# First attention of a two-layer block: norm applied on ScalarE, two tiles per denominator, decay in PSUM, split reciprocals

### Which function is being tuned?

```python
x = x + first_attention(layernorm(x))
x = x + gated_layer(layernorm(x))        # silu(x Wg) * (x Wu), then Wd; 384 hidden, int weights / 127
x = x + second_attention(layernorm(x))   # causal softmax, 16 heads
x = x + experts(layernorm(x))            # 8 experts of 512, gates from a k-th value

def first_attention(x):                  # 16 sequences x 256 tokens x 128 channels, 16 heads of 8
    x_prev = shift_by_one_token(x)
    k = (x * mix_k + x_prev * (1 - mix_k)) @ Wk.T     # v and r likewise
    r = sigmoid(...)
    # per head, ew = exp(-exp(decay)), u = first, carries sa, sb = 0
    # token by token:
    #   eu = exp(u + k);  ek = exp(k)
    #   num = sa + eu * v
    #   den = sb + max(sum_over_head(eu), 1e-6)
    #   sa = ew * sa + ek * v;  sb = ew * sb + sum_over_head(ek);  wkv = num / den
    return (r * wkv) @ Wo.T
```

### Which lines change?

The norm's application becomes `x * rstd + shift` on ScalarE, with the shift made on GpSimd and statistics kept in a ring of four. `eu` is no longer computed: since exp(u + k) is exp(u) exp(k), ScalarE scales the kv product by exp(u), and the head-sum weights hold a second set of columns scaled by exp(u). Denominators and reciprocals are made for two tiles in one operation (64 rows). The reciprocal is split into two fp32r halves stacked on 128 rows, and spread by one product per sequence in that format. The `1 + tanh` is opened on ScalarE and multiplied on GpSimd. Tiles lag by two steps instead of one. The constant decay lies in PSUM. The expert weights are split later, inside the second attention, without the way through DRAM, and the gated layer uses other banks for two of its three product pairs.

```diff
+            row, chans = i * HEADS + h, slice(h * DH, h * DH + DH)
+            out[chans, C_SUM + i * P + row] = 1.0
+            out[chans, C_SUM + i * P + PAIR_ROWS + row] = 1.0
+            for half in range(2):
+                out[half * PAIR_ROWS + row, C_SPREAD + i * P + h * DH:C_SPREAD + i * P + h * DH + DH] = 1.0
     inv = np.float32(10000.0) ** (-np.arange(0, DR, 2, dtype=np.float32) / np.float32(DR))
...
+        def norm12_stats(dve, n):
...
+            dve.tensor_scalar(minus_mean[:, slot, :], moments[:, slot, :, 0], -1.0, None, ALU.mult).then_inc(norm12.centre, 1)
+
+
+        def norm12_rstd(pool, n):
...
+            act.wait_ge(norm12.shift, n + 1)
+            if n >= 2:
+                act.wait_ge(norm12.turned, n - 1)
+            xt = blocks(n % NT)
+            for j in range(TB):
+                act.activation(xn[:, n % 2, j, :], xt[:, j, :], ACT.Identity, bias=shift[:, slot, j:j + 1],
+                               scale=rstd[:, slot, j:j + 1]).then_inc(norm12.ready, 1)
+
+
+        def norm12_turn(pe, n):
...
-            sp.dma_start(cst[:, :], consts).then_inc(consts_in, 16)
+            sp.dma_start(cst[:, 0:C_TABQ], consts[:, 0:C_TABQ]).then_inc(consts_in, 16)
...
             sp.dma_start(int_raw, ints).then_inc(ints_in, 16)
+            sp.dma_start(cst[:, C_TABQ:C_COLS], consts[:, C_TABQ:C_COLS]).then_inc(tables_in, 16)
+
+            sp.wait_ge(f_down, NT)
             sp.dma_start(raw, w1_in).then_inc(raw_in[0], 16)
-
-            for n in range(2 * PIECES):
-                sp.wait_ge(w_split, 2 * n + 2)
-                sp.dma_start(split_dram[n // PIECES * 2:n // PIECES * 2 + 2, :, at_tile(n % PIECES, SPLIT)].rearrange("k p t -> p k t"),
-                             halves[:, n % 2, :, :].bitcast(F32)).then_inc(w_stored[n % 2], 16)
...
-                sp.dma_start(w2h[:, at].bitcast(F32), split_dram[2, :, at]).then_inc(w_in[1][i], 16)
-                sp.dma_start(w2l[:, at].bitcast(F32), split_dram[3, :, at]).then_inc(w_in[1][i], 16)
+            sp.wait_ge(w_low, PIECES)
+            sp.dma_start(raw, w2_in).then_inc(raw_in[1], 16)
...
-                src = raw[:, at_tile(n % PIECES, SPLIT)]
-                hi, lo = halves[:, n % 2, 0, :], halves[:, n % 2, 1, :]
+                at = at_tile(n % PIECES, SPLIT)
+                hi, lo = (w1h, w2h)[n // PIECES][:, at], (w1l, w2l)[n // PIECES][:, at]
                 pool.wait_ge(raw_in[n // PIECES], 16)
-                if n >= 2:
-                    pool.wait_ge(w_stored[n % 2], 16 * (n // 2))
-                pool.tensor_copy(hi, src).then_inc(w_split, 1)
-                pool.wait_ge(w_split, 2 * n + 1)
-                pool.tensor_tensor(lo, src, hi.bitcast(F32), ALU.subtract).then_inc(w_split, 1)
+                pool.tensor_copy(hi, raw[:, at]).then_inc(w_high, 1)
+                pool.wait_ge(w_high, n + 1)
+                pool.tensor_tensor(lo, raw[:, at], hi.bitcast(F32), ALU.subtract).then_inc(w_low, 1)
...
+                if s == 0:
+                    norm12_rstd(pool, 1)
+                    norm12_rstd(pool, 2)
+                elif s % 2 and s < NT:
+                    norm12_rstd(pool, s + 2)
+                    norm12_rstd(pool, s + 3)
...
+            def numerators(t, par):
+                pool.wait_ge(c_sa, t * 2 + 2)
+                pool.wait_ge(act2, t * 2 + 2)
+                if t >= 1:
+                    pool.wait_ge(c_open, t)
+                pool.tensor_tensor(num, first_kv[:, par, :, :], sa[:, par, :, 0:T], ALU.add).then_inc(c_num, 1)
+                pool.wait_ge(c_num, t + 1)
+                if t >= RING:
+                    pool.wait_ge(c_gated, t - RING + 1)
+                pool.tensor_tensor(opened[:, t % RING, :], th1[:, par, :], num.rearrange("p b t -> p (b t)"), ALU.mult).then_inc(c_open, 1)
...
-                        norm_apply(pool, norms[2], s + 1, 1 - par)
+                        norm3_apply(pool, s + 1, 1 - par)
+                    if s >= 1 and u % 2:
+                        split(4 * (s - 1) + u // 2)
...
+                norm12_apply(act, s + 1)
+                if s % 2 == 0 and s >= LAG:
+                    reciprocals_high_part(s // 2 - 1)
                 if s >= 2:
-                    act.wait_ge(c_gated, s - 1)
+                    act.wait_ge(c_kv, s - 1)
+                    act.wait_ge(sums_done, s - 1)
                 act.wait_ge(proj_done, s * 3 + 1)
                 act.activation(ek[:, par, :], ps[:, 1, :], ACT.Exp).then_inc(act1, 1)
-                act.activation(eu[:, par, :], ps[:, 1, :], ACT.Exp, bias=vec[:, V_FIRST:V_FIRST + 1]).then_inc(act1, 1)
-                act.wait_ge(proj_done, s * 3 + 3)
-                act.activation(th[:, par, :], ps[:, 3, :], ACT.Tanh, scale=0.5).then_inc(act1, 1)
                 if s == NT - 1:
                     gated_high_part(0, 0)
                 else:
                     copy_xT(s + 1, 1 - par)
+                act.wait_ge(proj_done, s * 3 + 3)
+                if s >= 1:
+                    act.wait_ge(act2, s * 2 - 1)
+                act.activation(th, ps[:, 3, :], ACT.Tanh, scale=0.5).then_inc(act1, 1)
+                act.wait_ge(act1, s * 2 + 2)
+                if s >= 2:
+                    act.wait_ge(c_open, s - 1)
+                act.activation(th1[:, par, :], th, ACT.Identity, bias=1.0).then_inc(act2, 1)
+                act.wait_ge(c_kv, s + 1)
+                act.activation(first_kv[:, par, :, :], kv[:, par, :, :], ACT.Copy, scale=ew[:, 2:3]).then_inc(act2, 1)
...
+            def reciprocals_high_part(p):
+                act.wait_ge(c_den, p * 3 + 3)
+                if p >= 1:
+                    act.wait_ge(c_spread, 2 * p)
+                act.activation(rec_halves[0:PAIR_ROWS, :], rec, ACT.Copy).then_inc(rec_hi, 1)
...
+                if s + 1 < NT and s >= 0:
+                    norm12_apply(act, NT + s + 1)
...
+            dve.tensor_scalar(hdecay, one, ew[:, 4:5], None, ALU.mult).then_inc(setup, 1)
+            first = cst[:, C_SUM:C_SPREAD].rearrange("p (i r) -> p i r", i=2 * SEQS)[:, :, PAIR_ROWS:P]
+            dve.tensor_scalar(first, first, ew[:, 2:3], None, ALU.mult).then_inc(sums_ready, 1)
...
+            def times_v(t, par):
+                dve.wait_ge(proj_done, t * 3 + 2)
+                dve.wait_ge(act1, t * 2 + 1)
+                if t >= 2:
+                    dve.wait_ge(act2, t * 2 - 2)
+                dve.tensor_tensor(kv[:, par, :, :].rearrange("p b t -> p (b t)"), ps[:, 2, :], ek[:, par, :], ALU.mult).then_inc(c_kv, 1)
+
+
...
+                if t >= 2:
+                    dve.wait_ge(c_num, t - 1)
+                dve.wait_ge(c_kv, t + 1)
                 for b in range(SEQS):
-                    dve.tensor_tensor_scan(sa[:, b, 1:T + 1], decay, kv[:, b * T:(b + 1) * T], 0.0,
+                    dve.tensor_tensor_scan(sa[:, par, b, 1:T + 1], ps[:, 7, 0:T], kv[:, par, b, :], 0.0,
                                            ALU.mult, ALU.add).then_inc(c_sa, 1)
-                dve.wait_ge(c_den, t * 3 + 2)
...
+            def reciprocals(p):
+                dve.wait_ge(sums_done, 2 * p + 2)
+                dve.tensor_tensor_scan(sden[:, 1:T + 1], hdecay[0:PAIR_ROWS, :], ps[0:PAIR_ROWS, 4, 0:T], 0.0, ALU.mult, ALU.add).then_inc(c_den, 1)
+                dve.wait_ge(c_den, p * 3 + 1)
+                dve.scalar_tensor_tensor(den, ps[PAIR_ROWS:2 * PAIR_ROWS, 4, 0:T], 1e-6, sden[:, 0:T], ALU.max, ALU.add).then_inc(c_den, 1)
+                dve.wait_ge(c_den, p * 3 + 2)
+                if p >= 1:
+                    dve.wait_ge(rec_lo, p)
                 dve.reciprocal(rec, den).then_inc(c_den, 1)
 
 
+            def reciprocals_low_part(p):
+                dve.wait_ge(rec_hi, p + 1)
+                dve.tensor_tensor(rec_halves[PAIR_ROWS:P, :], rec, rec_halves[0:PAIR_ROWS, :].bitcast(F32), ALU.subtract).then_inc(rec_lo, 1)
+
+
             def gate_sums(t, par):
-                dve.wait_ge(c_num, t + 1)
+                dve.wait_ge(c_open, t + 1)
                 dve.wait_ge(c_spread, t + 1)
-                dve.tensor_tensor(wkv, ps[:, 5, :], num, ALU.mult).then_inc(c_wkv, 1)
-                dve.wait_ge(c_wkv, t + 1)
-                dve.wait_ge(act1, t * 3 + 3)
                 if t >= 2:
                     dve.wait_ge(o_done, t - 1)
-                dve.scalar_tensor_tensor(gated[:, par, :], th[:, par, :], 1.0, wkv, ALU.add, ALU.mult).then_inc(c_gated, 1)
...
+                if s % 2 == 0 and LAG <= s <= NT:
+                    reciprocals(s // 2 - 1)
                 if s == NT:
                     gated_low_part(0, 0)
-                if live(s - 1):
...
+                if live(s - LAG - 1):
+                    residual(s - LAG - 1, o_done, 0.5, resid1, wo_bank(s - LAG - 1))
+                if s % 2 == 0 and LAG <= s <= NT:
+                    reciprocals_low_part(s // 2 - 1)
+                if s == 0:
+                    norm12_stats(dve, 1)
+                    norm12_stats(dve, 2)
+                elif s % 2 and s < NT:
```

(164 more changed lines are left out.)

254 lines of the change are left out of this document (113 added, 141 removed).

### What does the profiler show before the change?

One profiled execution on the slowest core, in us unless ns is written; L12 is line 12 of the kernel. 1 busy time (PEld: TensorE's weight loads), 2 busy tenths in 40 slices (PEclk: granted clock), 3 DMA queues, 4 the chain that ended last, 5 costly groups with the idle time before them and its releaser, 6 DMA issues.

```text
span 506.0 us, 9729 instructions; the slowest of 8 cores (498.3 to 506.0 us)
## 1 busy us (share of the span) xinstructions
PE 420.7 (83%) x3723; PEld 327.2 (65%) x3723; DVE 421.9 (83%) x984; ACT 231.8 (46%) x371; POOL 172.9 (34%) x187
## 2 busy tenths in 40 slices
PE   3878776764787797999999999999999998888771
PEld 1666555543676686777777777778777666665551
DVE  3699999988898963888798888888888678589997
ACT  2312222221133212566556565566655666476672
POOL 1234444432544400303024060604103233466563
PEclk9979999997799998699999999999999999899997
DMA  7911111144121308930000000000000000000000
GB/s 218 278 55 43 41 43 42 43 139 153 42 83 43 120 6 232 298 137 3 1 3 1 3 1 2 1 3 1 1 3 3 1 1 2 1 1 1 1 1 21
DMA packets 9981, 26.19 MB, mean 52 GB/s; under 512 B 816, under 2 KB 2352, under 8 KB 9680
## 3 DMA queue, kind: packets, MB, share of 16 engines
q1 hardware_dynamic: 9936, 25.57, 15.9%
HBM read 16.92 MB, written 8.65 MB: 51 GB/s over the span
## 4 chain that ended last, share of the span: by engine, by line
PE 49%; DVE 30%; issue 11%; POOL 4%; ACT 1%; DVEq 0%; POOLq 0%
PE ps L1269 12%; PE ps L1244 10%; PE ps L1284 9%; DVE xn L331 4%; DVE search_halves L1070 4%; DVE sa L770 3%; PE ps L1255 2%; DVE rec L773 2%; PE ps L1298 2%; DVE small L1083 2%; PE ps L1222 2%; PE ps L1167 2%; DVE small L1086 1%; PE ps L1329 1%; DVE probs L911 1%
## 5 line engine op out<-in xcount | busy, mean ns | idle before, releaser
L620 ACT ACTIVATE probs<-probs 128x768 f32<-128x768 f32 x128 | 108.0, 844 | 88.7 <-DVE probs L911 87.7
L911 DVE SCALAR_TENSOR_TENSOR probs<-ps,cst 128x768 f32<-128x768 f32 x128 | 117.6, 952 | 35.7 <-PE ps L1269 35.6
L320 POOL TENSOR_TENSOR rstd<-vareps,minus_half 128x4 f32<-128x4 f32 x24 | 24.4, 1018 | 189.7 <-DVE vareps L313 189.6
L1269 PE MATMUL ps<-qk 24*128 24x256 f32 (+1 forms) x1024 | 72.5, 360 | 1.4 <-DVE probs L911 1.4
L1269 PEld LDWEIGHTS ps<-qk 24*128 24x128 f32 x1024 | 58.6, 192 | 14.2 <-issue 9.7
L1284 PE MATMUL ps<-probs,vx 128*32 128x256 f32 (+1 forms) x1024 | 56.0, 338 | 0.4 <-ACT ot L694 0.4
L503 POOL TENSOR_TENSOR hl<-h,hh 128x512 fp32r<-128x512 f32 x32 | 41.0, 1284 | 27.3 <-ACT hh L637 26.9
L331 DVE TENSOR_SCALAR xn<-x,moments,rstd 128x128 f32<-128x128 f32 x72 | 44.7, 730 | 6.3 <-POOL rstd L320 6.3
L886 DVE TENSOR_TENSOR qk<-ps,cst 128x512 f32<-128x512 f32 x64 | 43.6, 683 | 4.3 <-PE ps L1244 4.2
L1244 PE MATMUL ps<-axh,wqkv_hi 128*128 128x256 f32 x128 | 42.4, 332 | 3.0 <-DVE axl L858 1.9
L1284 PEld LDWEIGHTS ps<-probs,vx 128*32 128x32 f32 x1024 | 27.3, 110 | 20.6 <-issue 2.5
(11 more groups left out here) (178 smaller groups left out, 933.3 us busy)
## 6 DMA issues: line engine op xcount, KB each, us to landing
expert_weights_split<-halves SPq DMA_DIRECT2D x16, 512.0 KB, 2.8
raw<-w_dram SPq DMA_DIRECT2D x2, 2048.0 KB, 11.3
w1h<-expert_weights_split SPq DMA_DIRECT2D x4, 512.0 KB, 13.6
w1l<-expert_weights_split SPq DMA_DIRECT2D x4, 512.0 KB, 16.0
w2h<-expert_weights_split SPq DMA_DIRECT2D x4, 512.0 KB, 15.5
w2l<-expert_weights_split SPq DMA_DIRECT2D x4, 512.0 KB, 17.9
cst<-consts_dram SPq DMA_DIRECT2D x1, 833.5 KB, 9.5
wts<-weights_in_dram SPq DMA_DIRECT2D x1, 576.0 KB, 7.2
```

Source lines behind the costliest of these rows:

```text
L320: pool.tensor_tensor(rstd[:, par, :], vareps[:, par, :], minus_half[:, :], ALU.pow).then_inc(norm.rstd, 1)
L620: act.activation(p, p, ACT.Exp, scale=12.0 ** -0.5).then_inc(a_p, 1)
L911: dve.scalar_tensor_tensor(probs[:, k % 4, 2 * pair:2 * pair + 2, :], ps[:, 2 + 2 * pair:4 + 2 * pair, 0:KEPT], -CLIP, limits, ALU.max, AL ...
L1269: mm = pe.matmul(ps[:, 2 + h, at:at + T - first_key], qk[rows, u, T + first_key:T + first_key + P], qk[rows, u, first_key:T], start=True, ...
```

### What were the times without the change?

| | |
|---|---|
| time, median of 3 (lowest to highest) | 506.41 us (506.39 to 506.5) |
| profiled execution: its time, span of its slowest core | 507.81 us, 506.0 us |
| busy over the span: TensorE, VectorE, ScalarE, GpSimd | 420.7, 421.9, 231.8, 172.9 us |
| kv product of the first and of the last tile of the first attention starts at | 25.72, 110.03 us |
| last gated-layer product group (fh) ends at | 182.77 us |
| VectorE work of a tile, first attention: nu; sden scan; den; each gating product; residual | 0.68; 0.67; 0.42; 0.69; 0.62 us |
| VectorE norm statistics of a tile: bn_stats, bn_aggr, vareps | 0.85, 0.38, 0.17 us |
| VectorE work of a tile, gated layer: fh; fxl; residual | 1.87; 0.68; 0.68 us |
| TensorE work of a tile: head sums of ek; of eu; spreading; four transposes; output product | 1.02; 1.03; 1.13; 0.66; 1.06 us |
| pitch of the 512-column projection products (starts at 62.67, 62.91, 63.15) | 0.24 us |
| TensorE, down projection of the gated layer, a tile | 2.68 us |
| GpSimd, split of 512 weight columns: high part; low part | 0.69; 1.30 us |
| GpSimd, first 135 us: num; xTl; rstd, mean of one | 1.18; 1.24; 1.02 us |

### Did it help?

Faster: a run takes 7.7% less time than it did.

The kernel after the change takes 467.72 us (median of 4, 467.04 to 468.18) against 506.46 us for the kernel before: ratio 0.9229, 95% interval 0.9212 to 0.9247, 39 us faster. The forecast was 466.

What follows compares the result with a forecast made beforehand. The prediction took VectorE to bound the kernel where the change acts, with TensorE coming level afterwards. Its sum was 506.4 - 26 - 3 - 10 - 4 + 3 = 466 us, range 456 to 479.

Steps and rivals of the forecast that it cites:

- The diagnosis: First attention, before the change: VectorE sets the pace, busy 29.39 of 30 us, one tile a gapless ring of 11.6 us.
- 7.9 us a tile: First attention after the change: forecast time per tile, saving about 26 us over seven steps.
- 6.9 us a tile: First attention: VectorE's forecast need per tile after the listed operations are taken off and the small ones added.
- TensorE takes over: First attention: TensorE comes level with VectorE, its products and transposes needing together 7.5 us a tile.
- The sum: Start, first attention and handover: about 26 us from seven tile steps, some 3 from earlier projections and a smoother handover.
- The slow applications of the norm: Norm applications of 5.86 us in the gated layer and 3.87 in the handover vanish: 4 us more saved.
- the step of the gated layer: Gated layer: step falls from 7.5 us to TensorE's 6.2; about 1.2 us in each of eight steps, 10 us.
- 3 us given back in the second attention: Second attention: GpSimd's expert-weight splits, 16 times 2.0 us, mostly hidden; second weight load ahead of a norm costs 3 us.

### Why was the prediction right in its time and where it was wrong?

**The main cause, as measured.** The first two layers were bound by VectorE, and two parts of the change took load from it. Moving the splits of the expert weights out of these layers, alone, made the kernel before 4.1% faster (ratio 0.9586, 21 us): beside a split, the norm's four operations on VectorE took 2.49 us, without one 1.11. The other parts together gave the remaining 18 us, mainly the norm's move: with the first attention's norm put back on VectorE in the kernel after, 14 of the 39 us were lost again. Six tiles of the first attention took 73.7 us before, 64.1 with the splits moved, 54.4 with all but the norm's move, and 43.1 with everything. The 9.7 us of the middle step are the other parts together (no separate exp(u + k), reciprocals for two tiles, one gating product less, the new order); they were not taken apart, except that the decay in PSUM is worth nothing measurable: with it in SBUF the ratio was 0.9231 against 0.9229.

The norm's price is not its busy time alone. With it back on VectorE two tiles took 17.5 us instead of 14.6, and VectorE was busy only 15.14 of them. TensorE waited 2.32 us for the reciprocals instead of 0.74 and then worked at a lower granted clock (0.90 in this stretch instead of 1.00), so that its own busy time rose from 13.85 to 15.18 us.

**What held.**
- The diagnosis: VectorE, busy 29.39 of 30 us, bound the first attention. The forecast was 7.9 us a tile; it is 7.3. VectorE was taken at 6.9 us a tile and measures 6.4, mainly as the scans, held up to about 2.0 us before, take 1.26; TensorE was taken at 7.5 and is busy 6.9 (13.85 of 14.6 us in two tiles). That TensorE takes over is only half of it: it is the fullest engine, but in two tiles it waits 0.74 us for VectorE's reciprocals and VectorE 1.25 us for its output product, so both sit in one ring. With the scans lengthened by 0.7 us just ahead of VectorE's wait, the wait shrank to 0.54 us and the two tiles stayed at 14.60 us. The sum had 29 us for start, first attention and handover; measured are 5.0 + 30.6 less 2.7 in two handovers.
- The slow applications of the norm (3.87 us in the first handover, 5.86 in the gated layer) went; they were given 4 us. Of the gated layer's 7.7 us, 3.3 are the step with the slow one (10.8 to 7.5 us) and 4.7 a step near the end in which two applications stood in a row (10.9 to 6.1 us), which the forecast did not single out; the other steps lost 0.2 us in all. The first slow one stands ahead of the last kv product, so its part is in the first attention's 30.6 us.

**What failed: the step of the gated layer.** It was to fall from 7.5 to TensorE's 6.2 us and give 10 us. It is 7.62. The busy times were read rightly, no engine but TensorE has 6 us to do; missed was a ring of waits through three engines, closed on ScalarE. The application waits for a shift whose statistics VectorE makes behind the product and the low part, the product hangs on the silu operations of one step, and the silu operations of the next stand behind the application: 7.62 us once round. With nothing but the norms' move to ScalarE in the kernel before, the step was 7.62 us as well, although the application stood behind the silu operations of its step there, as its statistics were of the same step. With the application moved behind the silu operations in the kernel after, where its statistics are of the step before, it was 5.87 us with TensorE busy throughout, and the kernel went to ratio 0.9105, 6 us faster. With the norm left on VectorE and only the splits moved, it was 6.14.

**What was mis-sized: the splits.** They stand in the forecast only as 3 us given back in the second attention. No run shows such a loss: from the first clipping to the end the kernel after takes 0.8 us more, less than kernels with the same second attention differ among themselves (304.5 to 305.8 us). The gain of moving them was counted, unnamed, under the norm, by pricing its application at the 2.49 us that the trace showed. For the full change the total is the same, which is part of why it came out within 2 us; for either part alone it would have misled: the norm's move alone gave 15 us, the splits' move alone 21, and sixteen splits put back beside the finished kernel cost 9.

The time is right, then, partly by luck, because errors met. Start and first attention gained 35.6 us where the forecast had 29 and a part of the 4, the gated layer 7.7 where it had 10 and the rest of the 4; the second attention gave back 0.8 us where it had 3, and the handovers gave back 2.7 that it did not have. What the handovers lose was not taken apart.

### What carries over to other kernels?

Before pricing an operation that moves to another engine, look at its shortest duration in the trace as well as its mean. Where the two differ, look at what runs beside the long ones; taking that away may give as much for less work. When work moves to an engine with room, ask what it waits for and what stands behind it in that engine's list. If its data come, over other engines, from the work just ahead of it in the list, and the next round of that work stands behind it, the list closes a ring, although every engine is idle part of the time. Moving the operation back in the list then helps only if its data were made a step earlier. Read the ring off the chain of waits; if the step is longer than the busiest engine's share, look for it there.

### What did the runs show of the hardware?

- VectorE operations between SBUF tiles are held up while GpSimd works: four 128x128 tensor-by-scalar operations took 1.09 to 1.12 us alone, 2.49 beside a split, 3.86 beside two and 5.86 beside a split and two memsets of together 3.55 us; an addition to 128x4 elements took 0.17 us or 0.81. Two scans of 256 columns with both inputs in SBUF took 1.26 us or 1.96 to 2.2; with the decay in PSUM they took 1.26 us in every tile, though GpSimd worked at the same time. This agrees with the Trainium skill, page "SBUF — State Buffer", section "Who interferes with whom": the two engines share a port pair, a VectorE operation with at most one SBUF input outside the two-port modes does not contend, and the later of two contenders waits for the whole instruction of the other.
- The same application costs more on ScalarE: four operations in 1.64 us against 1.11 on VectorE undisturbed. It was still the better place, as ScalarE had the room (10.3 of 14.6 us busy after the change).
- TensorE's granted clock fell behind one wait and not behind others. In the first attention it was 1.00 (2.4 GHz) in the kernel before from 60 to 90 us, and 1.00 in the kernel after from 37 to 66 us, with TensorE busy 27.65 of 29.13 us. With the first attention's norm back on VectorE it was 0.86 over the six tiles; in the two of them looked at, slow products came right behind a wait of 2.32 us. In the gated layer's ring TensorE was busy 6.13 of 7.62 us and kept 1.00.
